# Gated linear attention and a two-expert FFN on eight cores: ScalarE's order behind a column group

### What does this kernel compute?

```python
def _L0_attn_ref(x, Wq, Wf, Wi, Wo, g_weight):
    q = x @ Wq
    f = x @ Wf
    i = x @ Wi
    q = q * jax.nn.sigmoid(q)
    g = jax.nn.log_sigmoid(f)
    k = 1.0 - jnp.exp(g)
    # 16 heads of 128; q scaled by DK ** -0.5; v = i
    def step(h, inp):
        q_t, k_t, v_t, g_t = inp
        h = h * jnp.exp(g_t)[..., None] + jnp.einsum('bhd,bhv->bhdv', k_t, v_t)
        return (h, jnp.einsum('bhd,bhdv->bhv', q_t, h))
    _, o = jax.lax.scan(step, h0, (q, k, v, g))
    res = _rms_norm(res, g_weight)      # res: o with its heads side by side
    return res @ Wo

x = x + _L0_attn_ref(_layernorm(x), ...)
x = x + _L0_ffn_ref(_layernorm(x), ...)  # the better of two experts for each token
```

### Which lines change?

For each unit of the front's main loop, ScalarE now does the state copy and the output evictions ahead of the exponentials. The hand-written order behind the loop (the last four jobs) is as it was, and so are the other engines.

```diff
                 for n in range(n_start, QL + 2):
                     take(n)
-                    for j in e_at.get(n, []):
-                        exps(j)
                     for j in hb_at.get(n, []):
                         state_bf(j)
                     for j in oe_at.get(n, []):
                         out_bf(j)
+                    for j in e_at.get(n, []):
+                        exps(j)
                 exps(NJ - 4)
                 take(QL + 2)
                 out_bf(NJ - 6)
```

### What did one profiled run look like?

One profiled execution on the slowest core, in us unless ns is written; L12 is line 12 of the kernel. 1 busy time (PEld: TensorE's weight loads), 2 busy tenths in 40 slices (PEclk: granted clock), 3 DMA queues, 4 the chain that ended last, 5 costly groups with the idle time before them and its releaser, 6 DMA issues.

```text
span 4505.2 us, 61026 instructions; the slowest of 8 cores (4459.2 to 4505.2 us)
## 1 busy us (share of the span) xinstructions
PE 4106.6 (91%) x24224; PEld 2281.6 (51%) x24224; DVE 1341.3 (30%) x2667; ACT 762.6 (17%) x1278; POOL 532.5 (12%) x599
## 2 busy tenths in 40 slices
PE   6799999988639999999999998588999999999997
PEld 3555555533225555555555554244555555555553
DVE  5555555565411221212212121112121221212212
ACT  4355555532110000000000000000000000000000
POOL 1000000000031111111111111041111111111113
PEclk9899999999859999999999999798999999999999
DMA  7212121166759977777777776379777777777775
GB/s 125 33 34 39 29 34 29 25 145 131 148 111 211 165 136 137 134 135 137 135 137 132 138 134 127 77 161 210 137 138 136 132 135 138 137 134 133 138 137 145
DMA packets 90036, 543.51 MB, mean 121 GB/s; under 512 B 12112, under 2 KB 12496, under 8 KB 36064
## 3 DMA queue, kind: packets, MB, share of 16 engines
q0 software_dynamic: 77040, 493.10, 59.8%
q1 hardware_dynamic: 12720, 46.51, 4.7%
HBM read 941.35 MB, written 47.24 MB: 219 GB/s over the span
## 4 chain that ended last, share of the span: by engine, by line
PE 66%; DMA 4%; issue 1%; POOL 0%; another core or an unknown queue 0%; ACT 0%; DVE 0%; POOLq 0%; DVEq 0%; ACTq 0%; SPq 0%
PE pg L1294 22%; PE py L1319 22%; PE pu L1301 22%; DMA xg<-xln_d,idxt 2%; DMA yac<-x_d,idxt 1%; DMA wsl<-wall,idxw 1%; PE pg L1273 1%; POOL wsl L1119 0%; POOL tabu L1098 0%; ACT xs L1205 0%; DVE yac L1259 0%; POOL out_s L1139 0%; POOLq L1108 0%; POOLq L1118 0%
## 5 line engine op out<-in xcount | busy, mean ns | idle before, releaser
L1294 PE MATMUL pg<-xs,wsl 128*128 128x256 bf16 (+2 forms) x6144 | 1066.8, 327 | 8.7 <-issue 4.6
L1301 PE MATMUL pu<-xs,wsl 128*128 128x256 bf16 (+2 forms) x6144 | 1062.1, 326 | 1.7 <-issue 1.7
L1319 PE MATMUL py<-wsl,hb 128*128 128x512 bf16 x4608 | 1017.8, 384 | 25.8 <-DVE yac L1259 20.3
L1294 PEld LDWEIGHTS pg<-xs,wsl 128*128 128x128 bf16 x6144 | 602.6, 98 | 412.1 <-issue 16.6
L1301 PEld LDWEIGHTS pu<-xs,wsl 128*128 128x128 bf16 x6144 | 600.8, 98 | 400.3 <-issue 3.1
L1249 DVE TENSOR_TENSOR hb<-tmp,pu 128x384 bf16<-128x384 bf16 (+2 forms) x384 | 213.0, 555 | 1805.0 <-PE pu L1301 1772.5
L1319 PEld LDWEIGHTS py<-wsl,hb 128*128 128x128 bf16 x4608 | 455.0, 99 | 581.6 <-issue 52.5
L1119 POOL DMA_INDIRECT wsl<-wall,idxw x384 | 360.1, 938 | 2648.9 <-PE pu L1301 1645.8
L1216 ACT ACTIVATE tmp<-pg 128x384 bf16<-128x384 f32 (+2 forms) x384 | 188.1, 490 | 2711.1 <-PE pg L1294 2669.9
L1259 DVE SCALAR_TENSOR_TENSOR yac<-py,tabu,yac 128x512 f32<-128x512 f32 x576 | 432.1, 751 | 701.1 <-PE py L1319 653.5
L839 PE MATMUL pp<-xb,wq 128*128 128x512 bf16 x1024 | 237.8, 385 | 12.9 <-DVE xb L592 12.9
(11 more groups left out here) (140 smaller groups left out, 1935.6 us busy)
## 6 DMA issues: line engine op xcount, KB each, us to landing
xt<-x_tm SPq DMA_DIRECT2D x16, 768.0 KB, 6.6
x_d<-xt SPq DMA_DIRECT2D x16, 768.0 KB, 12.8
xb<-x_fm POOLq DMA_DIRECT2D x16, 512.0 KB, 48.0
wq<-wqh POOLq DMA_DIRECT2D x16, 512.0 KB, 5.1
wi<-wip POOLq DMA_DIRECT2D x8, 1024.0 KB, 8.0
wf<-wfh POOLq DMA_DIRECT2D x16, 512.0 KB, 6.0
xln_d<-xlt SPq DMA_DIRECT2D x16, 512.0 KB, 10.1
xb<-wod POOLq DMA_DIRECT2D x6, 1024.0 KB, 25.7
```

The lines of the kernel that those rows point to most:

```text
L1294: mm = t.matmul(pg[n % 2][:, 0:w * 128], wt[:, k * 128:(k + 1) * 128], xs[:, c0:c0 + w * 128], start=(k == 0), stop=(k == NK - 1))
L1301: mm = t.matmul(pu[n % 2][:, 0:w * 128], wt[:, H + k * 128:H + (k + 1) * 128], xs[:, c0:c0 + w * 128], start=(k == 0), stop=(k == NK - 1))
L1319: mm = t.matmul(py[y % 4][:], hb[:, h0:h0 + 128], wt[:, c * 512:(c + 1) * 512], start=(c == 0), stop=(c == FC - 1))
```

### How fast was the old version?

| | |
|---|---|
| time, median of 3 runs | 4499.65 us (4495.47 to 4504.68) |
| time of the profiled execution | 4506.74 us |
| span of its slowest core | 4505.2 us (cores: 4459.2 to 4505.2) |
| TensorE (PE) busy | 4106.6 us, 91% |
| VectorE (DVE) busy | 1341.3 us, 30% |
| ScalarE (ACT) busy | 762.6 us, 17% |
| GpSimd (POOL) busy | 532.5 us, 12% |
| 400 to 600 us: PE, DVE, ACT busy | 186.40, 108.37, 104.41 of 200 us |
| granted TensorE clock, 400 to 600 us | 0.99 |

### What was predicted before the run?

It took TensorE to bound the kernel between 200 and 850 us: 41.1 + 7.3 = 48.4 us of waits for ScalarE, less about 3 us for new waits, 45 us off 4499.65, gave 4454 us, range 4444 to 4471 us.

### Faster or slower?

New time over old: 0.9838, so faster.

The kernel after takes 4429.07 us, median of 4 runs (4422.29 to 5102.62 us), against 4499.09 us (4 runs of the kernel before beside it). The ratio is 0.9838 with a 95% interval of 0.9816 to 0.9861, 1.4 to 1.8% faster. The forecast was 4454 us, with a range of 4444 to 4471: the direction was right, the gain of 45 us was far too small.

What follows compares the result with a forecast made beforehand.

Steps and rivals of the forecast that it cites:

- TensorE's waits for squared outputs and for the state copy: Between 200 and 850 us, TensorE's waits for ScalarE: 41.1 us in 26 for osq, 7.3 us in 12 for hbf.
- the idle place ahead of the exponentials: ScalarE's 1.00 us wait for VectorE before a group's exponentials, where evictions of 0.67 and 0.58 us would begin.
- the scores' slack: Scores follow the exponentials four microseconds later without waiting for VectorE, so a delay of some 0.25 us is absorbed.
- Its case for a slower kernel: In every head, later exponentials push VectorE's chain past the scores: 50 TensorE waits of 2 us, about 4515 us; chance 0.02.
- 3 us for new ones: Between column groups, ScalarE and VectorE have less slack as TensorE speeds up 6 to 7%: about 3 us taken back.

### Why the direction was right and the size wrong

**The main cause.** TensorE set the pace of the front, and in every head it stood three times for ScalarE, whose state copy and output evictions were queued behind exponentials that themselves waited for VectorE. Moving them ahead removed all three waits: a head went from 51.70 to 47.25 us, and the stretch from the first to the last square sums from 736.6 to 671.1 us (mean of the cores). That stretch alone makes 65.5 us of a measured gain of 70 us between the medians, or 73 us by the ratio. With the new order behind only one of a head's twelve column groups, the one that holds its last exponentials, a head took 49.72 us: 1.98 us less for one wait of 1.69 us, and the other waits were unchanged.

**Right: which waits go.** The prediction took TensorE's waits for squared outputs and for the state copy as the gain, 48.4 us between 200 and 850 us. They all went; no wait of TensorE for ScalarE is left in that window.

**Right: the exponentials pay nothing that matters.** It said that evictions fit into the idle place ahead of the exponentials and that a small delay is absorbed by the scores' slack. ScalarE still waits 60.7 us for wt in 50 places after (70.9 before), and no scores in that window wait, though their slack fell from 3.51 to 1.75 us in the place looked at. (The 50 waits are those of all exponentials; one in four of them has neither a copy nor evictions queued behind it.) Its case for a slower kernel, VectorE's chain pushed past the scores, did not come: new waits of 1.1 us for the masked scores are all there is in the whole front. The time it gave for that case doesn't follow either: 50 waits of 2 us against 48 us regained make about 4552 us, not 4515.

**Wrong: the sum.** The gain was added up as 48.4 us of listed waits less 3 us for new ones. Three of its terms were mis-sized and one was left at nothing, all to the low side.

1. It counted idle time as the price of a wait. A wait also breaks the overlap of matmuls around it. From the start of an f group to the start of the v group behind the square sums it took 5.32 us with a wait listed as 1.46 us, and 3.56 us without: 0.30 us more than listed. The wait of 1.69 us cost 0.29 us more than listed, that of 0.55 us 0.15 us more. A head had 3.70 us of listed waits and became 4.45 us shorter; over some 14 heads the missing 0.75 us is about 10 us. In the Trainium skill, "TensorE: Matmul & The Clock Gate", Step-by-step: what each phase is for, the drain of one matmul overlaps the fill of the next, and an isolated matmul can't hide its drain. The trace agrees in kind, with the 0.17 us of a column group's end that the next matmuls overlap when there is no wait.
2. It summed over 200 to 850 us and the change acts from the first to the last head. The whole front lost 46.1 us of waits for squares (41.1 in the window), 8.9 us for the state copy (7.3), and 3.6 us of one longer wait near its start: 10 us that were left out.
3. It put at nothing what the clock does behind a long wait. Near the start of the front one wait for the squared outputs was 5.52 us before and 1.90 us after. Behind the first the granted clock was 0.58 to 0.75 on all eight cores, part of the way at the half level of 1.2 GHz, behind the second 1.00 on all eight, and the work there took 2.2 us less. The variants that kept the 5.52 us (the state copy alone ahead; the square sums later) show the low clock too, 0.58 to 0.75, and those with 1.90 us (the evictions alone ahead; the new order in one unit) show 1.00 on the cores that had their full clock otherwise.
4. It took back 3 us for new waits, argued from less slack and from no row. Only 1.1 us came.

Put right, the sum is 45 + 10 + 10 + 2 + 2 = 69 us. The measured change of the stretch and of its start makes 65.5 + 5.6 = 71.1 us; some 2 us of it are short dips of the clock on cores of the kernel before (granted 0.97 to 0.98 in 100 us pieces), which its three quietest cores, at 734.5 to 734.7 us, hardly had. Without them the front's gain is 69 us, which the sum accounts for. The ratio's 73 us has an interval of 63 to 83 us and asks for nothing more, but it doesn't rule out a small part from behind the front: from the start of the output projection's later columns to the first gathered tokens it took 285.9 us before and 280.5 us after (means of the cores), while the cores of the one execution after range from 264.5 to 286.9 us. Whether an earlier arrival there helps was not tried and stays open.

**Why both moves were needed.** Behind a head's first q group TensorE asks first for the squares and then for the state copy. With the evictions alone ahead, the waits for squares vanished but those for the copy rose from 12.0 to 31.7 us (1.03 us behind the first q group in place of 1.69, and 1.11 us behind the fourth f group in place of 0.55), and a head was 2.40 us shorter at best; with the copy alone ahead it was 1.02 us shorter; with both, 4.45 us. And with ScalarE untouched and TensorE's square sums done one unit later, a head was only 0.34 us shorter: the waits turned up at the outputs (1.68 us) and for the state copy (1.50 instead of 0.55 us). So the lag of ScalarE was the cause, and not the place where TensorE asked.

### What carries over to other kernels?

When a fixed-order engine waits on one thing while finished work for the bottleneck engine is queued behind it, put the finished work first; the idle place ahead of the blocking operation is what pays for it. Price a wait of TensorE by the distance between the starts of its neighbours with and without it, not by the listed idle time alone, and sum over the whole range of the loop that the change touches. Where two results are needed at one point, moving one of them alone only shortens the wait or changes its name: here 1.69 us became 1.03 us for the other result, or 1.37 us for the same one, and went only with both.

### What did the runs show of the hardware that was not expected?

A listed wait of 1.46 us cost TensorE 1.76 us and one of 1.69 us cost 1.98 us. The surplus, 0.29 to 0.30 us, was the same in these two, both with the square sums right behind the wait, and came off the time in full when the wait was gone. A listed wait of 0.55 us with the outputs behind it cost 0.70 us, a surplus of 0.15.

Behind one idle stretch of 5.52 us TensorE's granted clock was 0.58 to 0.75 over the next 6 to 7.5 us, on all eight cores; behind 1.90 us at the same place it was 1.00 on all eight. The half clock added 2.2 us to the 3.6 us of idle time.

With next to no waits in it the stretch of the square sums is regular to 0.2 us: eight cores took 671.0 to 671.2 us for it, at a granted clock of 1.00 from 200 to 800 us, where before they took 734.5 to 739.8 us, five of them with the clock at 0.97 or 0.98 in some 100 us piece.
